# Decoder kernel: the experts of layer 0 issue the loads of the stage behind them, and the last routed tile gets its own index and weight buffers

**Profile.** How to read it: one execution, slowest core, us unless ns; L and a number is a source line. 1 busy time by engine, 2 the same in 40 slices (tenths; PEclk the granted TensorE clock), 3 DMA queues, 4 the chain that set the end, 5 groups by cost and what they waited for, 6 DMA issues and landing times. The chain is left out here.

```text
span 2145.0 us, 38131 instructions
## 1 busy us (share of the span) xinstructions
PE 1575.7 (73%) x9276; PEld 1031.3 (48%) x9277; DVE 1354.2 (63%) x4435; ACT 848.7 (40%) x1806; POOL 826.3 (39%) x1069
## 2 busy tenths in 40 slices
PE   5979999569999957856565756565644364999995
PEld 4855555446676633433333333333332252766673
DVE  2544544444444423899999999999999725444443
ACT  1214444112222213657575757575755421222222
POOL 1331111025555523234535353535453422555554
PEclk9999999779999976877787778787766576999997
DMA  7400000412122233000000000000030052222123
GB/s 262 156 5 11 11 10 6 160 37 34 32 34 33 32 93 118 6 1 7 1 6 0 6 0 6 0 6 0 6 118 1 1 202 72 34 32 34 32 33 94
DMA packets 68005, 92.85 MB, mean 43 GB/s; under 512 B 8306, under 2 KB 60404, under 8 KB 67380
## 3 DMA queue, kind: packets, MB, share of 16 engines
q1 hardware_dynamic: 45460, 66.19, 9.0%
q0 software_dynamic: 17472, 20.50, 6.0%
q10 hardware_dynamic: 4960, 4.99, 0.8%
HBM read 70.65 MB, written 21.01 MB: 43 GB/s over the span
## 5 line engine op out<-in xcount | busy, mean ns | idle before, releaser
L1455 PE MATMUL c_t<-ident,c_prob 128*128 128x128 f32 x512 | 111.7, 356 | 320.7 <-POOL c_prob L1250 318.4
L1250 POOL TENSOR_TENSOR c_prob<-w_up,c_prob 128x512 f32<-128x512 f32 x128 | 162.4, 1268 | 442.0 <-ACT c_prob L1811 442.0
L1942 DVE MATCH_REPLACE8 w_up<-c_top,w_up 128x256 f32<-128x256 f32 x768 | 308.5, 409 | 0.2 <-issue 0.2
L1938 DVE MAX8 c_top<-w_up 128x8 f32<-128x256 f32 x768 | 286.2, 414 | 0.8 <-DVE c_top L1938 0.2
L2475 PE MATMUL e_u<-w_up,e_xgT 128*128 x624 | 284.9, 600 | 1.9 <-DVE e_xgT L2557 1.4
L2496 PE MATMUL e_yb<-w_down,e_hidT 128*128 x1248 | 282.5, 379 | 1.1 <-DVE e_hidT L2565 1.1
L1455 PEld LDWEIGHTS c_t<-ident,c_prob 128*128 128x128 f32 x512 | 72.0, 177 | 363.5 <-POOL c_prob L1250 308.7
L2496 PEld LDWEIGHTS e_yb<-w_down,e_hidT 128*128 128x128 f32 x1248 | 231.2, 190 | 30.7 <-issue 2.5
L2525 ACT ACTIVATE e_hid<-e_raw 128x512 f32<-128x512 f32 x156 | 98.3, 630 | 274.2 <-DVE e_raw L2577 274.2
L2577 DVE TENSOR_TENSOR e_raw<-e_u,r_bias_up 128x512 f32<-128x512 f32 x156 | 107.9, 692 | 153.3 <-PE e_u L2475 153.3
L1811 ACT ACTIVATE c_prob<-w_up,c_neg_max 128x256 f32<-128x256 f32 x256 | 115.9, 500 | 214.8 <-DVE w_up L1942 214.8
(11 more groups left out here) (325 smaller groups left out, 3007.1 us busy)
## 6 DMA issues: line engine op xcount, KB each, us to landing
w_up<-in_L_up SPq DMA_DIRECT2D x16, 1024.0 KB, 13.8
w_down<-in_L_down SPq DMA_DIRECT2D x16, 1024.0 KB, 12.2
r_bias_up<-in_L_b_up SPq DMA_DIRECT2D x2, 4096.0 KB, 18.5
c_cT<-in_ctxT SPq DMA_DIRECT2D x16, 256.0 KB, 2.7
x_rows<-x_all SPq DMA_DIRECT2D x2, 2048.0 KB, 8.8
sums<-x_all SPq DMA_DIRECT2D x2, 2048.0 KB, 8.1
x_all<-in_x ACTq DMA_DIRECT2D x1, 2048.0 KB, 13.4
e_bias_down<-in_L_b_down SPq DMA_DIRECT2D x2, 1024.0 KB, 4.6
```

The costliest lines, as they stand in the source:

```text
L1250: nc.gpsimd.tensor_tensor(prob[:, u % 2, :, :], kept[:, u % 2, :, :], prob[:, u % 2, :, :], ALU.subtract).then_inc(c_p_ready, 1)
L1455: last = nc.tensor.transpose(t_bank[:, c:c + P], prob[:, u % 2, h, kt * P:(kt + 1) * P], g.ident[:, :])
L1938: nc.vector.max(top8[:, u % 2, h, r, :], src[h]).then_inc(top_step, 1)
L1942: last = nc.vector.match_replace(rest[:, u % 2, h, :], top8[:, u % 2, h, r, :], src[h], NEG)
```

**Starting point.**

| what | value |
| --- | --- |
| median of three runs | 2154.29 us |
| the profiled execution's own time | 2146.79 us |
| its span in the profile | 2145.0 us |
| TensorE busy | 1575.7 us, 73% |
| VectorE busy | 1354.2 us, 63% |
| ScalarE busy | 848.7 us, 40% |
| GpSimd busy | 826.3 us, 39% |

**Computes.**

```python
def _L0_ffn_ref(x, w_up, w_down, b_up, b_down, w_router):
    logits = jnp.einsum('bsd,ed->bse', x, w_router)
    top_vals, top_idx = jax.lax.top_k(logits, TOP_K)          # 2 of 8 experts
    router_weights = jax.nn.softmax(top_vals, axis=-1)
    up = jnp.einsum('eud,bsd->bseu', w_up, x) + b_up          # D 256 to U 1024
    h = jax.nn.gelu(up, approximate=False)
    down = jnp.einsum('edu,bseu->bsed', w_down, h) + b_down
    sel = jnp.take_along_axis(down, top_idx[..., None], axis=2)
    return jnp.einsum('bskd,bsk->bsd', sel, router_weights)

x = _layernorm(x + mixer(x))                    # layer 0
x = _layernorm(x + cross_attention(x, ctx))
x = _layernorm(x + _L0_ffn_ref(x, ...))         # experts of layer 0
x = _layernorm(x + _L1_attn_ref(x, w_qkv))      # layer 1: self-attention, 16 heads of 16
x = _layernorm(x + _L1_xattn_ref(x, ctx, ...))  # cross-attention, top 32 of 256 keys
x = _layernorm(x + _L1_ffn_ref(x, ...))         # experts of layer 1, silu
```

**Change tried.** In layer 0 the experts' SyncE program now issues the loads of wq, wk and wv (once the last up matmuls are done) and of the eight batches of rows (once all 39 tiles are added), before the block ends; the paired attention no longer loads them, and the cross-attention's weights go from ScalarE's queue to SyncE's. In both layers the last tile has its own buffers for place and weight, filled before the adding of the tile two before it; GpSimd's wait for the last adding at the end of its program is gone, SyncE's remains. The load of `bias_down` is issued after the first gather has landed, and VectorE waits for it only before the first result. The `Weights` object of the self-attention moves from a `Core` that is cleared behind the attention to the outermost one.

```diff
@@ paired_attention, SyncE
-                load_rows(0)
-                load_rows(1)
                 load(0)
-                for b in range(2, B):
-                    load_rows(b)
+                wc.load(sp)
                 sp.wait_ge(k_done, B)
                 prefetch(sp, "down")
@@ paired_attention, ScalarE
-                act.wait_ge(k_loaded[1], 16)
-                ws.load(act)
-                wc.load(act)
@@ expert_phase, GpSimd
-                for j in range(ROUTED - 3, ROUTED):
-                    scatter(j)
-                    if j + 1 < ROUTED:
-                        weigh(j + 1)
-                pool.wait_ge(y_stored, ROUTED * 16)
+                nc.gpsimd.tensor_copy(last_which[:, 0:1], r.results[:, last_tile:ROUTED]).then_inc(last_ready, 1)
+                nc.gpsimd.tensor_copy(last_place[:, 0:1], r.targets[:, last_tile:ROUTED]).then_inc(last_ready, 1)
+                pool.wait_ge(last_ready, 2)
+                pool.indirect_dma_start(out=last_weight[:, :], out_offset=None, in_=weight_rows[:, :],
+                                        in_offset=bass.IndirectOffsetOnAxis(ap=last_which[:, 0:1], axis=0))\
+                    .then_inc(last_loaded, 16)
+                scatter(last_tile - 2)
+                weigh(last_tile - 1)
+                scatter(last_tile - 1)
+                pool.wait_ge(y_stored, last_tile * 16)
+                pool.wait_ge(y_ready, ROUTED)
+                pool.indirect_dma_start(out=sums[:, :], in_=y[:, :], in_offset=None,
+                                        out_offset=bass.IndirectOffsetOnAxis(ap=last_place[:, 0:1], axis=0),
+                                        compute_op=ALU.add).then_inc(y_stored, 16)
@@ expert_phase, SyncE
+                sp.wait_ge(xg_loaded, 16)
                 sp.dma_start(bias_down[:, :], b_down.broadcast_to([P, E * D])).then_inc(bias_down_loaded, 16)
-                if out is not None:
+                if out is None:
+                    sp.wait_ge(up_ps, ROUTED * CH)
+                    load_next(sp)
+                    sp.wait_ge(y_stored, ROUTED * 16)
+                    load_rows(sp)
+                else:
                     sp.wait_ge(y_stored, ROUTED * 16)
@@ expert_phase, ScalarE
-                weighted(last_tile)
+                act.wait_ge(y_summed, ROUTED)
+                act.wait_ge(last_loaded, 16)
+                act.wait_ge(y_stored, last_tile * 16)
+                nc.scalar.activation(y[:, :], y_sum[:, :], ACT.Identity, scale=last_weight[:, 0:1]).then_inc(y_ready, 1)
@@ expert_phase, VectorE
                 def result(j):
                     e = expert(j)
+                    if isinstance(j, int) and j == 0:
+                        dve.wait_ge(bias_down_loaded, 16)
                     dve.wait_ge(down_ps, j + 1)
...
+                take(0)
                 dve.wait_ge(r.bias_loaded, 16)
-                dve.wait_ge(bias_down_loaded, 16)
-                take(0)
                 add_bias(0)
@@ decoder
-        experts(nc, a, g, 0, x_rows[0], sums[0], weight_rows[0], None)
+        here, there = Carve(g.w_up, 0, 6 * KC * U), Carve(g.w_up, 6 * KC * U, E * KC * U)
+        beyond, first = Carve(g.w_down, 6 * UC * D, E * UC * D), Carve(g.w_down, 0, 6 * UC * D)
+        ws = Weights(core, a, "s1", mats=(("wq", "L1_wq"), ("wk", "L1_wk"), ("wv", "L1_wv")), place=here)
+        k_rows = first.take(B * QT * D).rearrange("p (b t c) -> p b t c", b=B, t=QT)
+        k_loaded = [core.sem(f"k0_loaded{b}") for b in range(B)]
+
+        def load_rows(sp):
+            for b in range(B):
+                sp.dma_start(k_rows[:, b, :, :], sums[0][b * S:(b + 1) * S, :].rearrange("(t p) c -> p t c", p=P))\
+                    .then_inc(k_loaded[b], 16)
+
+        experts(nc, a, g, 0, x_rows[0], sums[0], weight_rows[0], None, ws.load, load_rows)
         with ExitStack() as second:
-            ws = Weights(Core(nc, second), a, "s1", mats=(("wq", "L1_wq"), ("wk", "L1_wk"), ("wv", "L1_wv")),
-                         place=here)
             wc = Weights(Core(nc, second), a, "c1", ...
```

More of the change, by code:

```diff
@@ L1044, in take, with paired_attention @@
         return self.tile[:, self.at - n:self.at]
-def paired_attention(nc, a, g, ws, wc, here, there, beyond, first, prefetch, sums):
+def paired_attention(nc, a, g, ws, wc, here, there, beyond, k_rows, k_loaded, prefetch):
     PAIRS = 4
@@ L1098, in paired_attention @@
         s_norm = Norm(core, "s1")
-        k_rows = first.take(B * QT * D).rearrange("p (b t c) -> p b t c", b=B, t=QT)
         k_stats = core.sb("k0_stats", [P, B, QT, 6])
@@ L1103, in paired_attention @@
         k_rstd = core.sb("k0_rstd", [P, B, QT])
-        k_loaded = [core.sem(f"k0_loaded{b}") for b in range(B)]
         k_stats_ready, k_moments_ready, k_var_ready, k_rstd_ready, k_done = (core.sem(f"k0_{n}") for n in (
@@ L1163, in load @@
                     sp.dma_start(cT[:, :, :], src.rearrange("(k p) s -> p k s", p=P)).then_inc(cT_loaded, 16)
-                def load_rows(b):
-                    sp.dma_start(k_rows[:, b, :, :], sums[b * S:(b + 1) * S, :].rearrange("(t p) c -> p t c", p=P))\
-                        .then_inc(k_loaded[b], 16)
-                load_rows(0)
-                load_rows(1)
                 load(0)
-                for b in range(2, B):
-                    load_rows(b)
+                wc.load(sp)
                 sp.wait_ge(k_done, B)
@@ L2338, in each_tile, with expert_phase @@
         body(j)
-def expert_phase(nc, g, tag, r, b_down, x_rows, sums, weight_rows, func, out):
+def expert_phase(nc, g, tag, r, b_down, x_rows, sums, weight_rows, func, out, load_next, load_rows):
     with ExitStack() as stack:
@@ L2359, in expert_phase @@
         weight = core.sb(f"{tag}_weight", [P, 1])
+        last_place = core.sb(f"{tag}_last_place", [P, 1], U32)
+        last_which = core.sb(f"{tag}_last_which", [P, 1], U32)
+        last_weight = core.sb(f"{tag}_last_weight", [P, 1])
         which_ready, weight_loaded, y_summed = (core.sem(f"{tag}_{n}") for n in ("which_ready", "weight_loaded", "y_summed"))
+        last_ready, last_loaded = (core.sem(f"{tag}_{n}") for n in ("last_ready", "last_loaded"))
         if out is not None:
@@ L2769, in decoder @@
             twin_attention(nc, a, g, "c0", w0, cross=True, causal=True, project=True, scale=DK ** -0.5)
-        experts(nc, a, g, 0, x_rows[0], sums[0], weight_rows[0], None)
+        here, there = Carve(g.w_up, 0, 6 * KC * U), Carve(g.w_up, 6 * KC * U, E * KC * U)
[8 more added lines that the diff above has]
+        experts(nc, a, g, 0, x_rows[0], sums[0], weight_rows[0], None, ws.load, load_rows)
         with ExitStack() as second:
-            here, there = Carve(g.w_up, 0, 6 * KC * U), Carve(g.w_up, 6 * KC * U, E * KC * U)
-            beyond = Carve(g.w_down, 6 * UC * D, E * UC * D)
-            ws = Weights(Core(nc, second), a, "s1", mats=(("wq", "L1_wq"), ("wk", "L1_wk"), ("wv", "L1_wv")),
-                         place=here)
             wc = Weights(Core(nc, second), a, "c1", mats=(("wq", "L1_wqT"), ("wk", "L1_wkT"),
@@ L2784, in prefetch, with experts @@
                     g.load_up(sp, a["L1_up"], range(6))
[L2786 to L2791, removed]
+            paired_attention(nc, a, g, ws, wc, here, there, beyond, k_rows, k_loaded, prefetch)
+        experts(nc, a, g, 1, x_rows[1], sums[1], weight_rows[1], out, None, None)
+def experts(nc, a, g, layer, x_rows, sums, weight_rows, out, load_next, load_rows):
     with ExitStack() as stack:
@@ L2809, in experts @@
         place_phase(nc, g, f"t{layer}", r, sums, weight_rows)
-        expert_phase(nc, g, f"e{layer}", r, w.b_down, x_rows, sums, weight_rows, func, out)
+        expert_phase(nc, g, f"e{layer}", r, w.b_down, x_rows, sums, weight_rows, func, out,
+                     load_next, load_rows)
 def _laid_out(i):
```

**Estimate beforehand.** No engine bounds the kernel where the change acts; chains of single steps do. Handover with layer 0's last tile 3.2, layer 1's last tile 1.5, gathers 1.1 and 0.9: 6.7 us off 2154.3, so 2147.6 us, range 2143.0 to 2152.0.

**After the run.** The edit saved 0.53% of the run time.

The changed kernel takes 2143.06 us, the median of 16 runs (2132.05 to 2151.32); 16 runs of the kernel before, three of them those told above, give 2154.41 us (2148.58 to 2160.74). The ratio is 0.9947, interval 0.9933 to 0.9961: between 8.4 and 14.4 us faster. The forecast was 2147.6 us in a range from 2143.0 to 2152.0, a gain of 6.7 us. The direction held and the gain was 11.4 us.

What follows compares the result with a forecast made beforehand.

Steps and rivals of the forecast that it cites:

- the handover: Layer 0's end to layer 1's attention: removed wait 3.1 us, later start costing 2.0, some tenths for one clearing less.
- The wait that goes away: Turning of first rows to TensorE's first projection, 6.0 us; with matrices early about 2.9 us remain, so 3.1 go.
- the later start: Attention's start: SyncE's eight loads (3.95 us) push it back an estimated 3 us; part given back, about 2 us.
- The smaller terms: Last tiles 1.6 us (layer 0) and 1.5 us (layer 1); first gathers 1.1 us and 0.9 us.
- The last tile: End of each layer's experts: ScalarE's scaling waits for weights; with them there, 1.6 us go in layer 0, 1.5 in layer 1.
- The first gather: Start of each layer's experts: without the bias load beside it, some 1.1 us go in layer 0, 0.9 in layer 1.
- the wait for wv: Start of layer 1's attention: wv releases the first projection 6.0 us behind the turning; loading matrices early removes 3.1 us.
- A better clock behind the handover: Attention's first 60 us: a follow-up theory expected granted clock about 0.75 instead of 0.64, worth 3 to 4 us.
- The way to slower: Block's end: eight issues hold every engine 3.95 us, TensorE idles longer, lower clock follows; 2159 us; slower by over 0.2%: 0.04.
- The second half: Serial start of the attention: TensorE, idle longer, comes back at the lower clock for more of it; no separate size.

**Why the prediction was right in its way and too small in its size.**

**The main cause.** The kernel got faster because waits at the edges of the stages went away. In one pair of traces the path through these edges shrank from 38.75 to 31.01 us, by 7.7 us: 3.3 us in the handover from the scaling of layer 0's last tile to the first projection of layer 1's attention (20.69 to 17.42 us), 2.4 us at the last tiles (2.56 to 1.61 and 2.49 to 1.00 us), 1.6 us at the first gathers (5.37 to 4.28 and 4.89 to 4.39 us), 0.4 us from one clearing of semaphores less. With the last tiles, the gathers and the clearing alone the kernel was 6.0 us faster, with the handover and the clearing alone 6.9 us; the intervals of both reach some 3 us to either side. The whole change measured 11.4 us (8.4 to 14.4); for the 3.7 us beyond the path no run shows a place.

**The step that failed.** The prediction's sum of 6.7 us had the handover wrong: with the clearing it was to give about 1.5 us and gave 3.7 us on the path. The wait that goes away was put at 3.1 us and measured 4.1 us; the later start was to cost 2.0 us and cost 0.8 us. The smaller terms missed the other way, so the path as a whole gave 7.7 us and not 6.7.

**The last tile: the mechanism was right, and one of two sizes.** The prediction said that the scaling waits for weights while the adding before it has landed, and that 1.6 and 1.5 us go. Measured were 0.95 us in layer 0 and 1.49 us in layer 1. The wait for the adding of the tile before is what remains, as its releaser in the changed kernel shows. What the prediction left out is that in layer 0 the early loads of wq, wk and wv run beside the weights of the tile before the last: these landed in 3.5 us instead of 2.7, and the last scaling came 1.61 us behind its sum. In the kernels that load the matrices late it came 0.89 and 1.04 us behind, which would have been the predicted gain (1.5 to 1.7 us).

**The first gather: right in layer 0, twice too much in layer 1.** The prediction said 1.1 and 0.9 us from keeping the bias load out of its way; measured were 1.09 and 0.50 us. In layer 0 the gather landed 1.83 us behind the end of its issue instead of 2.94, in layer 1 2.10 us instead of 2.65. With the bias load put back at the front (together with the old last tile) the step took 5.17 and 5.47 us again.

**The handover in its steps.** The step from the turning of the first rows to the first projection fell from 6.04 to 1.96 us, which is 4.1 us: the prediction had left 2.9 us for the turning and ScalarE's copy, a number that no row showed, and they take 1.96. It also named the wait for wv as the only thing to go. ScalarE's eleven issues had held the copy of the turned rows until 789.74 us, and wv the projection until 790.79, so that wv alone accounts for about 0.9 us of the 4.1: had wv landed early and the issues stayed where they were, the other 3.2 us would have remained. The start came 2.42 us later (8.09 to 10.51 us behind the scaling), as SyncE's eight issues of 3.95 us stand in front of the block's end, and 1.61 us came back because the rows were there (6.56 to 4.95 us from start to turning), so that 0.8 us were lost, not 2.0.

**What did not hold as a reason.** The wait for wv was put down to the matrices being loaded late. With all weights loaded late and only the rows early, the projection stood just as close behind the turning (1.95 us): ScalarE then issues at the block's start, its issues are done before the rows are turned, and wv lands in 5.3 us and not in 7.7, with the loads of rows mostly out of its way. Either half of the handover removes the wait. Early rows on top of early matrices even cost 1.1 us on the path: the handover took 16.35 us with the matrices early and the rows late, and 17.42 us with both early, because the early rows lengthen the block's end by 2.5 us and save 1.5 us behind it. Early matrices on top of early rows save 0.2 us in the handover (17.66 to 17.42 us) and lose 0.6 us at layer 0's last tile. These differences stand on single traces and are too small for the times to show: with the rows late the kernel took 0.9962 of the time before, with both early 0.9947, and the intervals overlap.

**Where the range failed.** With the measured terms the sum is 7.7 us and the time 2146.6 us, well inside the range. The measured 11.4 us stand at its edge, and two things lie between. First, the range was drawn around three runs of the kernel before that lay within 1.4 us, though the profiled execution of the same kernel, 2146.79 us, already stood 7.5 us away. Single executions scatter far more: 2143.4 to 2159.9 us over 34 runs of the kernel before, 2132.1 to 2151.3 us over 16 of the changed one. A part of the scatter sits in code that the change does not touch, and there it goes with the granted clock: layer 0's router took 18.8 us at 0.59 or 21.8 us at 0.50. The Trainium skill, "TensorE: Matmul & The Clock Gate", section "What's actually happening", says that the moment at which the clock changes is not tied to the kernel's start and differs from run to run, by half a microsecond either way. The two lengths of the router in seven traces agree with it in kind; their difference of 2.9 us is larger than the figure. Second, the same kernel with only the 0.4 us clearing put back measured 8.4 us (4.7 to 12.1), the one with the rows late 8.2 us (4.7 to 11.4) and the one with the weights late 5.4 us (2.2 to 8.4), on paths that are 7.4, 8.6 and 8.3 us shorter than before. Against these the 11.4 us look like a measurement on the high side rather than a gain that the path misses, but that is argued and not shown. A better clock behind the handover is not the missing part: TensorE's granted clock in the attention's first 60 us was 0.76 in the changed kernel and 0.61 in the one that differs by the clearing alone, and over whole executions its mean is no higher than before in any kernel with early matrices (0.843 against 0.845 to 0.847).

**The way to slower** did occur in its first half: all engines did stand at the block's end behind the eight issues, and the attention started 2.4 us later. It was paid for by what had been waited for behind the start. The second half, a lower clock in the start of the attention, cannot be told from the scatter: the granted clock of the attention's first 60 us was 0.64 before and 0.61, 0.64, 0.70 and 0.76 in the four kernels with early matrices.

**What to carry to other kernels.**

Where two stages meet, write down the whole path from the last result to the first use and not only the wait that one removes: a load issued ahead of a meeting of all engines saves its flight time but puts its issue time (here 3.95 us for eight) in front of everyone. By the path, the best place for what does not depend on the last result (the matrices) is ahead of the end, and for what does depend on it behind the meeting, if something else fills the time there (here GpSimd's memsets). But a load ahead of time runs beside others: here three of 256 KB made a small gather on the chain land 0.7 us later. Look also at what the issuing engine has to do next, since eleven issues on ScalarE held a copy back by 3.2 us that no wait for data explains. And take the scatter of single runs into a range before believing three that agree.

**What the runs showed of the hardware.**

The two lengths of unchanged code were new to me: layer 0's router, with 96 matmuls and 96 weight loads, takes 18.82 us at a granted clock of 0.59 or 21.75 us at 0.50, to the hundredth in seven traces, with nothing between. One clearing of semaphores with its meeting costs 0.4 us (2.70 or 2.75 against 2.31 us). A 256 KB load of a matrix took 7.7 us from issue to landing with eight loads of rows beside it (8.0 us in a second kernel) and 5.3 us with most of them out of its way. A gather of 128 routing weights landed in 2.7 or 2.8 us, and in 3.4 to 3.6 us behind three loads of 256 KB issued in the 2 us before it.
